# Causal attention scores contracted over 128 rows, with the keys of each head in their own row block

**Profile.** How to read it: one execution, slowest core, us unless ns; L and a number is a source line. 1 busy time by engine, 2 the same in 40 slices (tenths; PEclk the granted TensorE clock), 3 DMA queues, 4 the chain that set the end, 5 groups by cost and what they waited for, 6 DMA issues and landing times.

```text
span 1653.9 us, 26246 instructions
## 1 busy us (share of the span) xinstructions
PE 1299.0 (79%) x8624; PEld 647.7 (39%) x8624; DVE 977.9 (59%) x1936; ACT 894.0 (54%) x1622; POOL 821.6 (50%) x729
## 2 busy tenths in 40 slices
PE   4666734977999999999843977873978999984596
PEld 1222224863223223232222865332864222222485
DVE  4999883755655645546181776354535676746352
ACT  7877542545665665656451565432845255562483
POOL 1888554742765765657434660034851122335484
PEclk8899957989999999999975997986999597986798
DMA  9999613249999000000032221002230011111223
GB/s 264 154 113 145 1 33 113 77 109 192 72 190 36 1 1 1 1 1 1 1 122 59 74 64 37 0 26 60 78 91 2 9 37 32 36 40 38 67 79 100
DMA packets 237540, 105.72 MB, mean 64 GB/s; under 512 B 107618, under 2 KB 229090, under 8 KB 236388
## 3 DMA queue, kind: packets, MB, share of 16 engines
q1 hardware_dynamic: 227428, 83.45, 34.3%
q0 software_dynamic: 9984, 20.60, 3.7%
HBM read 35.79 MB, written 68.21 MB: 63 GB/s over the span
## 4 chain that ended last, share of the span: by engine, by line
PE 62%; DVE 15%; POOL 7%; issue 7%; ACT 4%; DMA 3%; SPq 1%; DVEq 0%; POOLq 0%; ACTq 0%
PE P L480 14%; PE P L1319 8%; POOL s_slots L1102 5%; PE P L1303 5%; DVE WK L416 4%; PE P L1889 3%; PE P L910 3%; PE P L1278 2%; DVE WK L2061 2%; PE P L931 2%; PE P L909 2%; PE P L911 2%; PE P L1849 2%; PE P L1850 2%; PE P L1334 2%
## 5 line engine op out<-in xcount | busy, mean ns | idle before, releaser
L1117 POOL DMA_INDIRECT s_outs<-WK x184 | 219.6, 1193 | 144.1 <-ACT WK L1001 105.9
L1455 POOL TENSOR_TENSOR WK<-WK 128x1024 f32<-128x1024 f32 x96 | 226.4, 2358 | 58.1 <-ACT WK L1404 57.6
L1495 DVE TENSOR_REDUCE y<-P 128x2 f16<-128x1024 f32 x128 | 157.6, 1231 | 150.4 <-PE P L1278 150.4
L1102 POOL DMA_INDIRECT s_slots<-WK x128 | 126.1, 985 | 130.7 <-DVE WK L792 94.5
L480 PE MATMUL P<-WK,w_hl 128*128 128x256 f16 (+1 forms) x1380 | 173.4, 280 | 3.5 <-issue 1.6
L1404 ACT ACTIVATE WK<-P 128x512 f32<-128x512 f32 x256 | 139.0, 595 | 50.5 <-PE P L1306 50.5
L365 POOL TENSOR_TENSOR WK<-WK 128x512 f32<-128x512 f32 x64 | 129.3, 2022 | 58.5 <-ACT WK L349 41.8
L480 PEld LDWEIGHTS P<-WK,w_hl 128*128 (+1 forms) x1380 | 132.6, 105 | 30.3 <-issue 13.1
L2061 DVE CUSTOM_DVE_ANT_0 WK<-P,WK 128x128 bf16<-128x128 f32 (+3 forms) x256 | 112.1, 488 | 53.0 <-PE P L1850 52.1
L1966 ACT ACTIVATE WK<-P 128x1024 f32<-128x1024 f32 (+3 forms) x128 | 88.9, 709 | 97.2 <-PE P L1875 96.7
L2035 POOL TENSOR_SCALAR_AFFINE_SELECT WK<-WK 128x256 f32<-128x256 f32 x128 | 52.1, 408 | 178.0 <-ACT WK L1966 176.9
(11 more groups left out here) (264 smaller groups left out, 2703.8 us busy)
## 6 DMA issues: line engine op xcount, KB each, us to landing
s_slots<-blank SPq DMA_DIRECT2D x4, 10270.0 KB, 74.2
WK<-s_slots SPq DMA_DIRECT2D x92, 130.0 KB
WK<-s_outs SPq DMA_DIRECT2D x32, 256.0 KB, 5.0
c_bounce<-raw SPq DMA_DIRECT2D x16, 256.0 KB, 2.0
s_outs<-WK POOLq DMA_INDIRECT x184
s_slots<-WK POOLq DMA_INDIRECT x128, 2.3
raw<-in_f_up SPq DMA_DIRECT2D x1, 2048.0 KB, 7.8
raw<-in_f_down SPq DMA_DIRECT2D x1, 2048.0 KB, 11.8
```

Of the source, the lines that this page charges most:

```text
L1102: nc.gpsimd.indirect_dma_start(s_slots[q], bass.IndirectOffsetOnAxis(ap=s_pos[:, t, i:i + 1], axis=0), rows_u[:, t, i, :], None).then_inc( ...
L1117: nc.gpsimd.indirect_dma_start(s_outs, bass.IndirectOffsetOnAxis(ap=blk_u[:, slot, t, TOK_SLOT:TOK_SLOT + 1], axis=0), s_o[:, ring, t, :], ...
L1455: nc.gpsimd.tensor_tensor(a_sum[:, g % 2, :, :], first, a_pt[:, m % PBUF, :, :], ALU.add)\
L1495: nc.vector.tensor_reduce(out=a_nm[:, g % 2, t, 0:65:64], in_=P[:, 0:2, :], op=ALU.max, axis=AX.X, negate=True).then_inc(a_max_done, 1)
```

**Old kernel.**

| quantity | value |
|---|---|
| median of 3 runs | 1659.19 (1658.67 to 1660.29) |
| time of the profiled execution | 1655.67 |
| its span in the trace | 1653.9 |
| granted TensorE clock, mean | 0.884 of full speed |
| causal stage in the trace | about 1244 to 1478 |
| first product for the maxima (L1850) | 1284.6 |
| TensorE busy over the span | 1299.0 (79%) |
| VectorE busy over the span | 977.9 (59%) |
| ScalarE busy over the span | 894.0 (54%) |
| write of a finished group to DRAM (`c_bounce`), issue to landing | 2.0 median |

**Computes.**

```python
def _L1_attn_b_ref(x, Wq, Wk, Wv, Wo, bo):
    b, s, _ = x.shape                       # 4, 512, 128
    Q = to_heads(x @ Wq)                    # 16 heads of HD = 8
    K = to_heads(x @ Wk)
    V = to_heads(x @ Wv)
    scores = jnp.einsum('bhqd,bhkd->bhqk', Q, K) * (1.0 / sqrt(HD))
    scores = jnp.where(causal_mask, -1e6, scores)
    weights = jax.nn.softmax(scores, axis=-1)
    attn = jnp.einsum('bhqk,bhkd->bhqd', weights, V)
    return attn.reshape(b, s, D_OUT) @ Wo + bo
```

**Modification.** The products ahead of the maxima are gone. The scores are now products over all 128 rows: the keys of each head stand in a copy in which the 96 rows of the other three heads are zero, so that the queries of all four heads can be multiplied at once and only one head counts. The copies are filled by four DMAs of 32 rows per group on the sync queue, into a ring of two groups; the zeros are set once by GpSimd at the start of the stage. The maxima stay products over 32 rows.

```diff
+        K_RING = 2
+        c_spread = [b[:, :, :].rearrange("p c s -> p (c s)").bitcast(F16).rearrange("p (r h s) -> p r h s", r=2, h=4)
+                    for b in (y, sq)]
...
+        def keys_of(G):
+
+            return c_spread[G % K_RING // 2][:, G % 2, :, :]
...
                 bank = bank_of(job_index("max", m, j))
-                if j % 2 == 0:
-                    nc.tensor.matmul(P[:, bank, :], c_k[:, G, 0:128], c_k[:, G, :], start=True, stop=True)
                 nc.tensor.matmul(P[:, bank, 0:w], c_q[lo:lo + 32, G, 128 * t:w], c_k[lo:lo + 32, G, 0:w],
...
                     row = job_index("row", G)
+                    pe.wait_ge(c_spread_ready[G % K_RING], 64 * (G // K_RING + 1))
...
-                    lo = 32 * (2 * pair + i)
-                    ins = nc.tensor.matmul(P[:, bank, 0:w], c_k[lo:lo + 32, G, 128 * t:128 * t + 128],
-                                           c_qm[lo:lo + 32, G % 2, 128 * t:S], start=True, stop=True)
+                    ins = nc.tensor.matmul(P[:, bank, 0:w], keys_of(G)[:, 2 * pair + i, 128 * t:128 * t + 128],
+                                           c_qm[:, G % 2, 128 * t:S], start=True, stop=True)
...
             pool.wait_ge(x_done, at[p])
+            nc.gpsimd.memset(c_spread[0], 0.0)
             nc.gpsimd.memset(c_nm[:, :, :, :], 0.0)
...
+            def spread_keys(G):
+                sp.wait_ge(c_parts_done, 2 * (G // 2) + 2)
+                for j in range(4):
+                    rows = slice(32 * j, 32 * j + 32)
+                    sp.dma_start(keys_of(G)[rows, j, :], c_k[rows, G, :]).then_inc(c_spread_ready[G % K_RING], 16)
+
+            sp.wait_ge(c_setup, 2)
+            for G in range(K_RING):
+                spread_keys(G)
             for G in range(NG):
...
                 sp.dma_start(c_bounce[G % 2], c_u[:, G % 2, :, :]).then_inc(c_u_written, 16)
+                if G + K_RING < NG:
+                    spread_keys(G + K_RING)
                 sp.wait_ge(c_u_written, 16 * (G + 1))
```

More of the change, by code:

```diff
@@ L1723, in hybrid @@
         c_setup = sem("c_setup")
+        c_spread_ready = [sem(f"c_spread_ready{r}") for r in range(2)]
         c_wo_loaded = sem("c_wo_loaded")
```

**Outcome.** New time over old: 0.9878, so faster.

The changed kernel took 1640.39 us (median of 4 runs, 1635.19 to 1641.15) against 1658.93 us for the kernel before (4 runs, 1653.36 to 1660.29). The ratio is 0.9878, with a 95% interval of 0.9839 to 0.9918: 18.5 us faster, where 9 us had been forecast. The profiled execution took 1635.19 us, with a span of 1633.5 us.

What follows compares the result with a forecast made beforehand. It took the TensorE-VectorE chain, mostly TensorE, to bound the loop: 11 us of pace plus 3 to 5 us at the start, less 3 us of waits and an unpriced VectorE share, about 9 us off: 1650 us, 8 in 10 between 1634 and 1672.

Steps and rivals of the forecast that it cites:

- 11 us of pace: In the loop over 16 groups: 0.7 us net saved per group, 11 us in all.
- 3 to 5 us at the start: Five units before the first scores: ten unread products lost, nothing added, at clock 0.51; 3 to 5 us saved.
- 3 us of waits: In the loop: 3 us allowed for waits, as keys should land close to when the next scores want them.
- an unpriced share for VectorE: In the loop: VectorE, busy 18.46 of 25 us at full clock, takes back part of the gain; no size given.
- the stated range: Whole kernel: 8 in 10 that the time falls between 1634 and 1672 us.
- 2.6 us of unread products per group: Each group at full clock: eight unread products removed, each moving the next product back by 0.32 us; 2.6 us saved.
- 1.9 us of scores: Each group: eight pairs of scores run one after the other, 0.23 us more each at mean width 320; 1.9 us added.
- 0.7 us net: Each group: unread products removed less scores added, 0.7 us saved.
- I expect a like clock: In the loop: 1,024 columns over all rows given up per unit against 1,280 gained, so clock about as before.
- The rival that the prediction feared: Loop: remaining mix fails to raise or hold the clock; 90 us more at 0.67 costs 22 us, 1672 us; slower: 0.26.
- fit behind the write: In the loop: four new key transfers fit behind a finished group's write, issued in 0.33 us; reads wait 2 us.

**Why the prediction was right in its direction and short by half.**

**The main cause.** The changed kernel is 18.5 us faster mainly because scores over all 128 rows let TensorE keep its full clock with the unread products gone. The unread products are the ones over all 128 rows that stood ahead of every second product for the maxima and that nothing read. Four kernels that differ in these two things (and in the transfers of keys that the wide scores need):

| | scores over 32 rows | scores over 128 rows |
|---|---|---|
| with unread products | 1658.93 and 1662.02 us; clock 0.89 | 1649.01 us; clock 0.99 |
| without them | 1663.66 us; clock 0.61 | 1640.39 us; clock 0.96 |

The clocks are those of the 15 groups from G0 to G15 in one trace of each, where G0 is the end of the first of the 16 groups of heads and G15 that of the last. The two times at top left are the medians of the two sessions; 1640.39 us is from the first session, the other two from the second. With the unread products taken out alone, the kernel did not get faster (ratio 1.0054, medians of that session 0.1% apart), because the clock fell to 0.61. With the wide scores alone it got 0.6% faster, although each group at full clock had become 0.5 us longer (11.06 against 10.57 us). Only together do they give 1.2%. And when the changed kernel's scores were cut back to 32 rows, with as many columns and still one after the other, the clock fell from 1.00 to 0.58 and the time rose from 1636.24 to 1680.46 us (both measured without the transfers of keys in the loop).

The clocks are not those of single traces only. The mean clock over the whole execution is known for every run: 0.846 to 0.857 in all 14 runs with scores over 32 rows and no unread products, 0.871 to 0.892 in the 19 runs of the kernel before in the second session, and 0.889 to 0.903 in all 18 runs with scores over 128 rows.

**How the forecast came to fit.** The sum of 9 us was made of 11 us of pace, 3 to 5 us at the start and 3 us of waits given back, with an unpriced share for VectorE. In the traces the loop gained about 4 us of pace, 1.1 us ahead of the first scores, 3.9 us from there to the end of the first group and about 7 us of clock behind it, and gave back 1.3 us at its end. Both large terms of the forecast were too big, and a gain in clock that was not forecast more than made up for them: without it the stage would have gained an estimated 6 us (14.7 less the 7 us behind the first group and 2 us within it). So the gain is twice the forecast for a reason that the forecast did not have, and that the time lies in the stated range all the same is in part luck.

**The work at full clock.** The prediction took away 2.6 us of unread products per group and added 1.9 us of scores, 0.7 us net. A group went from 10.57 to 10.27 us, so 0.3 us. Both terms were too large. The second score of a pair costs 0.22 us at 512 columns, not 0.32 us: a pair now holds TensorE for 0.54 us where it held it for 0.32. By that row it is an estimated 1.1 us per group rather than 1.9, and of that 0.5 us reached the group's time (10.57 to 11.06 us when the wide scores alone were put in). The eight unread products were worth 0.8 us per group, not 2.6, as putting them back showed (11.06 against 10.27 us). The slot of 0.32 us that each took was read rightly, but most of it did not come off the time. That it turned into waits for VectorE is read from the chain. That VectorE would "take a part of it back" was said in the prediction and not priced: the share of VectorE's maxima of the chain in a full-clock stretch rose from 24.5% to 33.9%.

**The five units ahead of the first scores.** The prediction gave the loss of ten unread products there 3 to 5 us, at a low clock where each costs double. Measured from the first product for the maxima to the first scores it was 1.1 us (10.43 to 9.34 us), and 1.2 us with the unread products taken out alone. This step failed for the same reason as the pace: VectorE was busy for 8.66 of those 9.34 us and left little to gain. From the first scores to the end of the first group, for which the prediction had only the pace of any group, the kernel gained 3.9 us more. Taking the unread products out alone gave 3.3 us of that at an unchanged clock of 0.50; scores one after the other, over 32 rows and at 0.50 too, cost about 1.5 us, and the changed kernel's clock, which rose before the group was over (0.75), gave back about 2.1 us.

**The clock.** "I expect a like clock" is the step that missed most. It was argued from columns over all rows, 1,024 given up against 1,280 gained per unit, and it made the clock a risk only on the slow side. In the trace the clock of the 15 groups went from 0.89 to 0.96, and two groups instead of six ran at 0.93 or less. Of the 11 us gained from the end of the first group to that of the fifteenth, about 4 are pace (14 times 0.3) and about 7 are clock. The rival that the prediction feared, a mix that no longer holds the clock, exists: it is what the unread products' removal does when the scores stay narrow. It was priced at 22 us, from a stretch with 149 products where another of the same length had 186 (a fifth fewer, and so a quarter more time for the same work, not "a quarter fewer"); between the two kernels that differ in the rows of the scores alone it was 44 us.

The Trainium skill ("TensorE: Matmul & The Clock Gate", section "What's actually happening") says that the clock follows how busy TensorE has lately been. Here the time in which it had products in flight does not tell the kernels apart: with scores over 32 rows it was busy 162.94 of 195.10 us (84%) at a clock of 0.58, with scores over 128 rows 132.26 of 148.40 us (89%) at 1.00, and the kernel before was at 0.51 while busy 23.98 of 25.00 us (96%). Taken as the busy share of a profile the rule does not sort these kernels, and the measurement decides. The same page of the Trainium skill says in its table "Why this matters for your kernels" that one product over 32 rows takes as long as one over 128, and that the gain lies in running several at once. The trace agrees: a product of 512 columns took 0.39 us over 32 rows and over 128, and a pair of scores 0.32 us side by side against 0.54 us in turn. What the rows do to the clock outweighed it.

**The transfers of keys.** Forecast 3 us of waits. In the trace TensorE waited 1.9 us once, for a transfer that took 3.5 us to land instead of 1.8, and the clock fell right behind that wait for parts of two groups (13.57 and 12.99 us against 10.27 us, together 6 us). Without the transfers the groups kept 10.2 us and the median was 1636.24 us, too close to 1640.39 us, from another session, for a price to be read. That the wait caused the drop of the clock is argued from its place, not shown; the two other traces with wide scores, in which no key came late, kept full clock up to the end of the fifteenth group. The prediction also had the four transfers "fit behind the write" of a finished group. They did not quite: the reads began 2.87 us after the write was issued instead of 2.0.

**What was given back.** Behind the end of the fifteenth group the stage became 1.3 us longer. There the sync queue's write and reads per group, 8.5 us, are the limit, while TensorE finished the last group in 5.1 instead of 6.8 us; 1.0 us of it is a write that was held up by the reads ahead of it, which had themselves been put back by an issue of keys. The zeroing took 3.5 us on GpSimd and delayed nothing that the trace shows.

**What stays open.** The stage accounts for 14.7 us of the 20.4 us between the two traces. The first product for the maxima came 4.8 us earlier in the changed kernel's trace than in that of before. Over four traces with the same code up to there this start varied by 5.5 us, so part of the gap between the two profiles can be chance; how much of the 18.5 us between the medians is, four runs of each can't say. It also stays open what it is about the rows that the clock follows: products over fewer rows also run side by side more often, and no run separates the two.

**What to carry to other kernels.**

Before an apparently useless product is removed, look at the granted clock beside it: it may be what keeps the clock up. Here the way to get rid of it was to let products that are needed use more rows of the array, even with zeros in three quarters of the weights and the pairs no longer side by side. Read the gain of a removed product at full clock from the chain and the next engine's idle time, not from its slot: here 0.32 us of slot was worth 0.10 us. The same holds at a low clock: ten slots of about 0.5 us were worth 1.1 us, where VectorE was nearly full. When a loop's pace improves, check the queue that drains its last results, as the end of the stage goes by that.

**What the runs showed of the hardware that was not expected.**

- With the same columns, the rows of the scores moved the granted clock from 0.58 (32 rows) to 1.00 (128 rows) over 15 groups, and the group from 14.0 to 10.2 us.
- Products in flight nearly all the time did not bring full clock: the kernel before was at 0.50 for a whole group with TensorE busy 15.08 of 15.33 us.
- Three quarters of the weights of the wide scores are zeros, and the clock held at 1.00 all the same.
- At 0.50 of the clock a group of the kernel without unread products took 12.96 us again and again (eight of 15), and one took 9.96 us at 0.94: nearly half the clock cost less than a third in time. In that faster group VectorE's maxima alone held 42.5% of the chain of waits, against 21.5% in a slow one.
- The kernel before spread over 1647 to 1670 us in 19 runs, and its time went with its mean clock, from 0.892 in the fastest to 0.871 in the slowest; the changed one spread over 1635 to 1641 us in four. The loop's clock differed between groups that do the same work.
